# Two fused layers on one core: order of the work at block boundaries, around the gate products and at the last store

## The chip, the cores and the metric

The kernel runs on one core of a Trainium2 chip. The metric is the device time of one execution in microseconds (us), as the median of several runs. The engines of the core are TensorE (PE in the profile, matrix multiply; PEld is its weight load), VectorE (DVE), ScalarE (ACT), GpSimd (POOL) and SyncE (SP), which only issues transfers here.

## The reference

Two layers with a residual, on x of shape (2, 1024, 256), fp32.

```python
x = L0_attn_hidden_states
xn = _layernorm(x, axis=-1)
x = x + _L0_attn_ref(xn, ...) + _L0_ffn_ref(xn, ...)   # layer 0
xn = _layernorm(x, axis=-1)
x = x + _L1_attn_ref(xn, ...) + _L1_ffn_ref(xn, ...)   # layer 1
```

Layer 0 attention is a memory lookup: q = xn Wq, sigma = elu(q) + 1, sigma times four banks of memories, each divided by sigma times its norm and weighted by a softmax over banks, then Wo. Layer 0 FFN rounds its operands to 8-bit floats: gelu(x Wg0) * (x Wg1), times Wl. Layer 1 attention has 16 heads with a compressed key and value (64 wide), a rotary part, a causal mask and a softmax. Layer 1 FFN is silu(gate) * up, times down, where gate, up and down each have a low-rank term and eight low-rank experts, of which a router picks two per row.

## The kernel before, in words

The rows are worked on in four blocks n = 0 to 3 of 512 rows, in order: batch b = n // 2, half c = n % 2. A block has four tiles t of 128 rows. Each engine has its own instruction stream, written out by hand, and the engines meet at semaphores. For each block the order is layer0(n), layer1(n) up to the FFN, then the queries and the 16 heads of the attention, and the attention's output product is spread over layer0(n + 1).

The attention of a head goes by units u: three for c = 0, eight for c = 1. For each unit TensorE makes scores (L1729 to L1733) and adds the negated maximum (L1744, L1748), ACT takes the exponential twice, to bf16 and to fp32 (L728, L729, `exps`), DVE makes the low part as their difference (L1197, `p_low`), and TensorE multiplies by the values (L1765 to L1767, `values`), LAG = 3 units later. So the last three units' values of the last head come at the end, after the loop of the scores. In between stand the transposes of the next block's normalised rows (L1364, `transposes`, fp32, eight matmuls, written to banks 0 and 1). They read xn, which DVE writes (L822, `normalise_rows`, four instructions) from rstd, which POOL makes early in the attention. DVE does this in the last head's step at unit ROWS_SLOT[c], 1 for c = 0 and 5 for c = 1, behind that unit's p_low. ACT then casts the turned rows to XH (L588, `rows_high`), behind context_high (L740) when c = 0, and DVE makes XL (L885, `rows_low`) and the 8-bit copy (L891, semaphore xq8). With XH TensorE begins layer 0 of the next block (L1416, L1421).

In layer 0, TensorE makes gate and up products (`ffn0`, L1441), the normaliser (L1404), and the halves of the previous block's output tiles: `output(i)` is half i % 2 of tile i // 2, twelve matmuls of 128x256 (L1354 to L1356). ACT copies gate and up to bf16 (L608, L609). DVE makes the reciprocals, then `gelu_inner`. The reciprocals are spread over the partitions by two matmuls each (`spread(j)`, L1474 and L1475, banks 2 to 5), DVE multiplies (`weigh(j)`, L971), and TensorE sums (`combine(j)`, L1481). The order around them is

```python
pe.wait_ge(S["r_ready"], n + 1)
pe.wait_ge(S["up_copied"], n * 4 + 2)
for j in range(4):
    spread(j)
output(2, 3)
```

In layer 1 of block 0 the weights of later stages are made as well. DVE splits the last FFN block's weights (`last_block_weights`, L1040 to L1043) and then runs the router chain (L1057 to L1070), which ends in xaw (L1075); TensorE turns xaw (L1588), and ACT and DVE split it into ZH and ZL (L1089), for the experts' part `gate_up_experts`. The FFN block m has its gate in bank gate_bank(m) = 2, 0, 4, 2, 0, 4 and its up product in the next bank; hidden(m) (L1103, L1105) sets hf_ready, hidden_low(m) (L1112) sets hs_ready. After the experts of m = 2 to 5 TensorE makes one product each of value and output weights (L1347, prep_product(G + m - 2)) in banks 6, 7, 6 and 2; ACT rounds them to GH (L576) and DVE makes GL (L862, g_lo). The down products `down` sum in banks 6 and 7, so they wait for the third GL. SP stores each block's 512 rows with one transfer when the last tile's output is added (L877, out_added; L387), and ends when all are stored.

Of the kernel before, what the change touches and what calls it, by code (L numbers as in the profile page):

```python
# [11 lines left out]
NC = T // CH  # L12
# [9 lines left out]
MASKED = -1e30  # L22
RING = 4
LAG = 3
ROWS_SLOT = (1, 5)
GELU_C, GELU_S = 0.044677734375, 0.796875


# [9 lines left out]
def fused_two_layers(nc, x_in, const_in, wq0_in, wo0_in, mem_in, mnorm_in, mrow_in, bw_in, bwself_in,  # L38
# [6 lines left out]
    with ctx:  # L45
# [252 lines left out]
        def prep_bank(i):  # L298
            if i < WD:
                return ps[:, 0:2, :].rearrange("p b n -> p (b n)")  # L300
            return ps[:, (6, 7, 6, gate_bank(3))[i - G] if i >= G else (i - WD) % 2, :]

        def wd_blocks(j):
            return [(2 * j + a, FM[2 * j + a][1]) for a in range(2)]
# [42 lines left out]
        @block.sync  # L347
        def _(sp):
            def load(dst, src, name):
                sp.dma_start(dst, src).then_inc(ld[name], 16)  # L350

            def x_rows(b, c):
                return x_in[b, row(c), :].rearrange("(t p) d -> p t d", p=128)

            def out_rows(b, c):
                return out[b, row(c), :].rearrange("(t p) d -> p t d", p=128)


            load(const[:, 0:C_SEL], const_in[:, 0:C_SEL], "ident")
            sp.dma_start(xg[:, 0], x_rows(0, 0)).then_inc(x_loaded[0], 16)  # L360
            load(r_wq0, wq0_in.rearrange("(k p) n -> p k n", p=128), "wq0")
            load(mem[:, :, :], mem_in, "l0")
            load(r_wg.rearrange("p k g n -> p k (g n)"), wg_in.rearrange("(k p) g n -> p k (g n)", p=128), "wg")
            load(r_wl, wl_in.rearrange("(k p) n -> p k n", p=128), "wl")
            load(r_lora[0:72, :], lora_in, "lora")
            load(r_gu.rearrange("p k g n -> p k (g n)"), wgu_in.rearrange("(k p) g n -> p k (g n)", p=128), "gu")
            load(r_wd[:, 0:NM - 1, :], wd_in[0:(NM - 1) * 128, :].rearrange("(m p) n -> p m n", p=128), "wd")
            load(r_wd[0:FM[-1][1], NM - 1, :], wd_in[(NM - 1) * 128:DFF, :], "wd")
            load(r_kva, wkva_in.rearrange("(k p) n -> p k n", p=128), "tail")
            load(r_bgu, bgu_in, "tail")  # L370
            load(r_ad[:, 0:NM - 1, :], ad_in[0:(NM - 1) * 128, :].rearrange("(m p) n -> p m n", p=128), "tail")
            load(r_ad[0:FM[-1][1], NM - 1, :], ad_in[(NM - 1) * 128:DFF, :], "tail")
            load(r_bd[0:64, :], bd_in, "tail")
            load(r_wkT, wkT_in, "wq")
            load(r_wqT, wqT_in, "wq")
            load(ra[:, :, :], ra_in.rearrange("(k p) n -> p k n", p=128), "kva")
            load(kvw[:, :], kvw_in.partition_broadcast(128), "kva")
            load(ebias[:, :], ebias_in.partition_broadcast(128), "kva")
            sp.dma_start(xg[:, 1], x_rows(0, 1)).then_inc(x_loaded[1], 16)
            sp.wait_ge(S["act8_ready"], 4)  # L380
            load(r_wvT, wvT_in, "late")
            load(r_wo, wo_in.rearrange("(h p) n -> p h n", p=128), "late")
            load(r_wqr.rearrange("p k h n -> p k (h n)"), wqr_in.rearrange("(k p) h n -> p k (h n)", p=128), "late")
            for b in range(B):
                for c in range(NC):
                    sp.wait_ge(S["out_added"], (b * NC + c + 1) * TPC)
                    sp.dma_start(out_rows(b, c), xg[:, c]).then_inc(stored, 16)  # L387
                    if b + 1 < B:
                        sp.wait_ge(stored, 16 * (b * NC + c + 1))
                        sp.dma_start(xg[:, c], x_rows(b + 1, c)).then_inc(x_loaded[c], 16)  # L390
            sp.wait_ge(stored, 16 * B * NC)


        @block.gpsimd
# [387 lines left out]
        def _(dve):  # L782
# [262 lines left out]
            def layer1(n):  # L1045
                b, c = n // NC, n % NC
                for g in range(2):
# [2 lines left out]
                    linked(v.tensor_copy(XH[:, :, ts], xnT[:, :, ts]))  # L1050
                    v.tensor_tensor(XL[:, :, ts], xnT[:, :, ts], XH[:, :, ts], ALU.subtract) \
                        .then_inc(S["xsplit_ready"], 1)
                if n == 0:
                    last_block_weights()

                dve.wait_ge(S["th_ready"], n + 1)
                linked(v.tensor_scalar(th, th, 1.0, 0.5, ALU.add, ALU.mult))  # L1057
                linked(v.tensor_tensor(bi, th, ebias[:, :].unsqueeze(1).broadcast_to([128, TPC, E]), ALU.add))
# [14 lines left out]
                for g in range(2):  # L1073
                    a = token_major_all(4)[:, :, E + 64 * g:E + 64 * g + 64]
                    ins = v.tensor_tensor(xaw[:, :, 64 * g:64 * g + 64].rearrange("p t (e r) -> p t e r", e=E),  # L1075
                                          a.rearrange("p t (e r) -> p t e r", e=E), by_rank, ALU.mult)
                ins.then_inc(S["xaw_ready"], 1)

                dve.wait_ge(S["kvs_ready"], n + 1)
                linked(v.tensor_tensor(ksq, kvs[:, :, 0:64], kvs[:, :, 0:64], ALU.mult))  # L1080
# [219 lines left out]
        def _(pe):  # L1300
            mm = nc.tensor.matmul

            def prep_product(i):
# [18 lines left out]
                elif i < G:  # L1322
                    k, hh = (i - WQ) // 2, (i - WQ) % 2
                    if i < WQ + 2:
                        pe.wait_ge(prep_sum, i - 1)
                        pe.wait_ge(ld["wq"], 32)
                    else:
                        pe.wait_ge(wq_lo, i - WQ - 1)
                    for a in range(8):
                        h = 8 * hh + a  # L1330
                        last = mm(prep_bank(i)[:, 64 * a:64 * a + 64], r_wqT[:, h, 128 * k:128 * k + 128], r_wkT[:, h, :],
                                  start=True, stop=True)
                else:
                    j = i - G
                    if j == 0:
                        pe.wait_ge(ld["late"], 48)
                        pe.wait_ge(S["kvs_ready"], 1)
                    elif j == 1:
                        pe.wait_ge(S["ktl_ready"], 1)
                    elif j == 2:  # L1340
                        pe.wait_ge(g_lo, 1)
                    else:
                        pe.wait_ge(S["hf_ready"], 4)
                    for a in range(2):
                        for r in range(2):
                            h = 2 * (2 * j + a) + r
                            last = mm(prep_bank(i)[64 * r:64 * r + 64, a * D:a * D + D], r_wvT[:, h, :], r_wo[:, h, :],  # L1347
                                      start=True, stop=True)
# [39 lines left out]
            def layer0(n, prev, last_context=None):  # L1388
# [89 lines left out]
                def combine(j):  # L1478
# [2 lines left out]
                    mm(ps[:, 6 + g, :], mem[:, j, :], sn[:, j % 4], start=bank == 0, stop=bank == 3) \  # L1481
                        .then_inc(S["comb_done"], 1)

                pe.wait_ge(S["r_ready"], n + 1)
                pe.wait_ge(S["up_copied"], n * 4 + 2)
                for j in range(4):
                    spread(j)
                output(2, 3)
                prep(GU + 2)
                for j in range(8):  # L1490
                    if j == 6:
# [36 lines left out]
            def layer1(n):  # L1528
# [50 lines left out]
                gate_up(0)  # L1579
                if n == 0:  # L1580
                    pe.wait_ge(wq_lo, 4)
                    pe.wait_ge(last_block_split, 4)
                if n:
                    pe.wait_ge(S["out_added"], n * TPC)
                gate_up(1, sides=(0,))
# [14 lines left out]
                for m in range(2, NM):  # L1600
                    if m >= 3:
                        gate_up(m)
                    gate_up_experts(m)
                    if n == 0:
                        prep_product(G + m - 2)
                pe.wait_ge(S["ktl_ready"], n + 1)
                if n == 0:
                    pe.wait_ge(g_lo, 3)

                def both_halves(dst, high_over_low, high_twice, low_over_zero, stop):  # L1610

# [207 lines left out]
                if not c:  # L1819
                    turn_context(H // 2 - 2)  # L1820
                for u in range(NU - LAG, NU):
                    if u == NU - 1 and n + 1 < B * NC:
                        pe.wait_ge(S["max_ready"], jn(H - 1, NJ - 1) + 1)
                        transposes(2 * n + 2)
                    values(H - 1, 1, u)
# [108 lines left out]
```

## Time and profile before

| | |
|---|---|
| median of 3 runs | 954.75 us (954.21 to 958.86) |
| profiled execution, its time | 957.12 us |
| profiled execution, its span | 955.0 us |
| PE busy | 906.7 us, 95% of the span |
| DVE busy | 770.7 us, 81% |
| ACT busy | 558.1 us, 58% |
| POOL busy | 293.4 us, 31% |
| mean granted TensorE clock | 0.996 |

The span runs from the first to the last instruction. An engine's busy time adds its instructions. A granted clock of 1.00 is 2.4 GHz, 0.50 is 1.2 GHz. The records of matmuls overlap, because they are pipelined. The chain of work that ended last lies on TensorE for 83% of the span and on DVE for 8%.

### The profile page before, as it was taken

How to read it: one execution, taken by the hardware profiler on the slowest of the kernel's cores; microseconds unless marked ns; L12 is line 12 of the kernel's file. 1: busy time of each engine (PE TensorE's matmuls, PEld its weight loads, DVE VectorE, ACT ScalarE, POOL GpSimd, SP SyncE). 2: the span in 40 equal slices, each digit the busy share in tenths (PEclk: the TensorE clock that was granted, in tenths of full speed). 3: DMA queues.
4: the chain of work that ended last, by engine and by line, in shares of the span. 5: the costliest groups of instructions: out<-in, count | busy, mean ns of one | idle time of the engine just before them, and what ended most of it. 6: DMA issues, size and time to landing. Idle time of an engine off the chain costs nothing.

```text
span 955.0 us, 24475 instructions
## 1 busy us (share of the span) xinstructions
PE 906.7 (95%) x8897; PEld 608.9 (64%) x9018; DVE 770.7 (81%) x1650; ACT 558.1 (58%) x1122; POOL 293.4 (31%) x378
## 2 busy tenths in 40 slices
PE   3998899998999999999999999999899999999998
PEld 1475566776656567666666665677565756666676
DVE  4888678888785899999977867888878589899993
ACT  1453357775423577787865135778443357787873
POOL 1521067551012722223210107655000362323221
PEclk9999999999999999999999999999999999999999
DMA  9503000000010000000000100000000000000000
GB/s 324 200 21 134 2 1 1 1 0 1 1 45 1 2 1 1 0 0 0 1 1 1 45 2 1 2 0 1 1 1 23 1 1 2 1 0 0 0 1 23
DMA packets 12581, 20.18 MB, mean 21 GB/s; under 512 B 1708, under 2 KB 10908, under 8 KB 12004
## 3 DMA queue, kind: packets, MB, share of 16 engines
q1 hardware_dynamic: 11716, 17.84, 5.4%
q10 hardware_dynamic: 800, 1.45, 0.4%
q8 instruction: 44, 0.72, 0.3%
q14 instruction: 21, 0.17, 0.1%
HBM read 17.19 MB, written 2.10 MB: 20 GB/s over the span
## 4 chain that ended last, share of the span: by engine, by line
PE 83%; DVE 8%; ACT 3%; issue 3%; POOL 1%; DMA 1%; ACTq 0%; POOLq 0%; DVEq 0%
PE ps L1355 8%; PE ps L1354 8%; PE ps L1356 8%; PE ps L1730 6%; PE ps L1731 6%; PE ps L1709 6%; PE ps L1729 5%; PE ps L1748 5%; PE ps L1766 3%; PE ps L1765 3%; PE ps L1767 3%; PE ps L1673 3%; PE ps L1441 3%; PE ps L1481 2%; PE ps L1712 2%
## 5 line engine op out<-in xcount | busy, mean ns | idle before, releaser
L728 ACT ACTIVATE arena<-ps 128x512 bf16<-128x512 f32 (+1 forms) x352 | 183.3, 521 | 87.0 <-PE ps L1748 69.9
L1183 DVE TENSOR_REDUCE pm<-ps 128x1 f32<-128x512 f32 (+3 forms) x384 | 205.5, 548 | 23.9 <-PE ps L1709 10.5
L1197 DVE TENSOR_TENSOR arena<-ps,arena 128x512 bf16<-128x512 f32 (+1 forms) x352 | 203.6, 587 | 23.5 <-ACT ps L729 21.7
L729 ACT ACTIVATE ps<-ps 128x512 f32<-128x512 f32 (+1 forms) x352 | 182.8, 519 | 0.0
L1765 PE MATMUL ps<-LAT,arena 128*128 128x65 bf16 x1152 | 141.6, 193 | 2.8 <-DVE arena L1197 2.4
L1766 PE MATMUL ps<-LAT,arena 128*128 128x64 bf16 x1152 | 142.3, 195 | 0.0
L1767 PE MATMUL ps<-LAT,arena 128*128 128x65 bf16 x1152 | 140.7, 191 | 0.0
L1730 PE MATMUL ps<-arena,KTH 128*128 (+4 forms) x384 | 125.0, 326 | 1.9
L1731 PE MATMUL ps<-arena,KTL 128*128 (+4 forms) x384 | 123.4, 326 | 0.0
L1765 PEld LDWEIGHTS ps<-LAT,arena 128*128 128x128 bf16 x1152 | 109.0, 96 | 17.7 <-DVE arena L1197 3.7
L1766 PEld LDWEIGHTS ps<-LAT,arena 128*128 128x128 bf16 x1152 | 108.0, 97 | 17.8
L1729 PE MATMUL ps<-arena,KTH 128*128 (+3 forms) x348 | 111.4, 320 | 1.1 <-DVE arena L1197 0.7
L1767 PEld LDWEIGHTS ps<-LAT,arena 128*128 128x128 bf16 x1152 | 108.8, 99 | 0.0
L1709 PE MATMUL ps<-KTH,arena 128*128 128x512 bf16 (+3 forms) x332 | 104.2, 317 | 2.4 <-DVE pm L1183 0.6
L1748 PE MATMUL ps<-maxd,onesb 128*128 128x512 bf16 (+3 forms) x318 | 101.8, 320 | 1.1 <-POOL maxd L471 1.1
L492 POOL TENSOR_TENSOR arena<-arena,linv 128x256 f32<-128x256 f32 x64 | 39.2, 613 | 170.3 <-DVE linv L1202 168.9
L513 POOL TENSOR_TENSOR arena<-arena,const 128x256 f32<-128x256 f32 x64 | 46.5, 727 | 129.1 <-ACT arena L695 128.5
L695 ACT COPY arena<-ps 128x512 f32<-128x512 f32 x64 | 37.5, 585 | 59.8 <-PE ps L1356 59.8
L471 POOL TENSOR_TENSOR maxd<-identb,nm 128x512 bf16<-128x512 bf16 x32 | 33.3, 1039 | 94.0 <-DVE nm L1190 61.0
L1712 PE MATMUL ps<-maskb,identb 128*128 128x128 bf16 x256 | 55.9, 218 | 1.3
L406 POOL TENSOR_TENSOR rstd<-ve,nhalf 128x2 f32<-128x2 f32 x16 | 11.6, 732 | 140.5 <-DVE ve L1024 136.4
L1731 PEld LDWEIGHTS ps<-arena,KTL 128*128 128x128 bf16 x384 | 37.5, 98 | 26.8
(268 smaller groups left out, 2150.2 us busy)
## 6 DMA issues: line engine op xcount, KB each, us to landing
xg<-x_dram SPq DMA_DIRECT2D x4, 512.0 KB, 4.9
arena<-wg_dram SPq DMA_DIRECT2D x1, 2048.0 KB, 14.7
arena<-wqT_dram SPq DMA_DIRECT2D x1, 2048.0 KB, 11.5
arena<-wo_dram SPq DMA_DIRECT2D x1, 2048.0 KB, 9.2
out_dram<-xg SPq DMA_DIRECT2D x4, 512.0 KB, 2.9
arena<-wgu_dram SPq DMA_DIRECT2D x1, 1376.0 KB, 14.1
const<-const_dram ACTq DMA_DIRECT2D x1, 1088.0 KB, 12.1
arena<-wl_dram SPq DMA_DIRECT2D x1, 1024.0 KB, 18.5
```

The source lines that it names most:

```text
L728: nc.scalar.activation(PH[:, p, cols], s, ACT.Exp)
L729: nc.scalar.activation(s, s, ACT.Exp).then_inc(S["ph_ready"], 1)
L1183: v.tensor_reduce(pm[:, par, at:at + 1], ps[:, bank, 0:w], AX.X, ALU.max, negate=True) \
L1197: v.tensor_tensor(PL[:, p, cols], ps[:, score_bank(c, u), cols], PH[:, p, cols], ALU.subtract) \
L1709: last = mm(ps[:, bank, 0:w], query(QTH, h, t, t + 1), KTH[:, half * 512:half * 512 + w], start=True, stop=half < c)
L1729: mm(dst, KTH[:, key], qh, start=k == 0, stop=False)
L1730: mm(dst, KTH[:, key], ql, start=False, stop=False)
L1731: mm(dst, KTL[:, key], qh, start=False, stop=False)
L1748: last = mm(ps[:, score_bank(c, u), at:at + (TPC - t0) * 128], onesb[:, :], maxd[:, par, t0:TPC, :].rearrange("p t c -> p (t c)"), start=F ...
L1765: mm(dst[:, 0:65], PH[:, p, tok], LAT[:, j, 0:65], start=u == 0 and t == 0, stop=False)
L1766: mm(dst[:, 0:64], PH[:, p, tok], LAT[:, j, 65:129], start=False, stop=False)
L1767: last = mm(dst[:, 0:65], PL[:, p, tok], LAT[:, j, 0:65], start=False, stop=u == NU - 1 and t == TPC - 1)
```

## The change

Six edits, none of which adds or drops arithmetic.

1. The next block's rows are normalised in slot 0 of the last head, behind its first p_low (of the head before), for both c; and they are turned one unit of values earlier, ahead of unit 1 of 3 (c = 0) and ahead of unit 6 of 5 to 7 (c = 1).
2. output(2) stands ahead of the waits for the reciprocals and the copies and of the spread; output(3) stays behind the spread.
3. last_block_weights stands behind xaw on DVE, and TensorE's wait for it ahead of the experts of the last FFN block.
4. The third and fourth products of value and output weights go to banks 5 and 3 instead of 6 and 2. The third waits for hf_ready 3 instead of the first GL, and the down products wait for the second GL instead of the third.
5. The last block's rows are stored tile by tile, in four transfers of 128 KB, each when its tile is added.
6. The last wait of SP counts 7 stores instead of 4.

```diff
-ROWS_SLOT = (1, 5)
+ROWS_SLOT = (0, 0)
...
-            return ps[:, (6, 7, 6, gate_bank(3))[i - G] if i >= G else (i - WD) % 2, :]
+            return ps[:, (6, 7, 5, 3)[i - G] if i >= G else (i - WD) % 2, :]
...
             for b in range(B):
                 for c in range(NC):
+                    if (b, c) == (B - 1, NC - 1):
+                        for t in range(TPC):
+                            sp.wait_ge(S["out_added"], (b * NC + c) * TPC + t + 1)
+                            sp.dma_start(out_rows(b, c)[:, t], xg[:, c, t]).then_inc(stored, 16)
+                        continue
...
-            sp.wait_ge(stored, 16 * B * NC)
+            sp.wait_ge(stored, 16 * (B * NC + TPC - 1))
...
-                if n == 0:
-                    last_block_weights()
-
                 dve.wait_ge(S["th_ready"], n + 1)
...
                 ins.then_inc(S["xaw_ready"], 1)
+                if n == 0:
+                    last_block_weights()
...
                     elif j == 2:
-                        pe.wait_ge(g_lo, 1)
+                        pe.wait_ge(S["hf_ready"], 3)
...
+                output(2)
                 pe.wait_ge(S["r_ready"], n + 1)
                 pe.wait_ge(S["up_copied"], n * 4 + 2)
                 for j in range(4):
                     spread(j)
-                output(2, 3)
+                output(3)
...
                 if n == 0:
                     pe.wait_ge(wq_lo, 4)
-                    pe.wait_ge(last_block_split, 4)
...
+                    if n == 0 and m == NM - 1:
+                        pe.wait_ge(last_block_split, 4)
                     gate_up_experts(m)
...
                 if n == 0:
-                    pe.wait_ge(g_lo, 3)
+                    pe.wait_ge(g_lo, 2)
...
                 for u in range(NU - LAG, NU):
-                    if u == NU - 1 and n + 1 < B * NC:
+                    if u == NU - (1 if c else 2) - c and n + 1 < B * NC:
                         pe.wait_ge(S["max_ready"], jn(H - 1, NJ - 1) + 1)
                         transposes(2 * n + 2)
```

## Rows read from the trace of the kernel before

**Rows 1.** The page, busy time, share and count of each engine: TensorE
```profile
PE 906.7 (95%) x8897; PEld 608.9 (64%) x9018; DVE 770.7 (81%) x1650; ACT 558.1 (58%) x1122; POOL 293.4 (31%) x378
```
**Rows 2.** Waits of TensorE, grouped: waiter, releaser, us in total, times, longest
```profile
...
PE ps L1416 <- ACT XH L588: 3.2, 4, 0.9
...
PE ps L1765 <- DVE arena L1197: 2.4, 3, 1.0
PE ps L1474 <- ACT arena L609: 2.4, 3, 0.8
...
```
**Rows 3.** Timeline of TensorE, first boundary: start, us, [idle before, releaser]
```profile
...
219.03 0.20 PE L1765 MATMUL ps<-LAT,arena 128*128 128x65 bf16 x1 [0.72 <-DVE arena L1197]
...
219.41 1.07 PE L1364 MATMUL ps<-const,arena 128*128 128x128 f32 x8
...
221.44 0.38 PE L1416 MATMUL ps<-XH,wq0L 128*128 128x512 bf16 x1 [0.77 <-ACT XH L588]
...
```
**Rows 4.** Timeline of DVE, first boundary
```profile
...
216.40 0.69 DVE L1197 TENSOR_TENSOR arena<-ps,arena 128x512 bf16<-128x512 f32 x1 [1.11 <-ACT ps L729]
217.01 1.37 DVE L822 TENSOR_SCALAR arena<-xg,mv,rstd 128x256 f32<-128x256 f32 x4
...
```
**Rows 5.** Timeline of ACT, first boundary, and one row of the second
```profile
...
217.01 0.59 ACT L729 ACTIVATE ps<-ps 128x512 f32<-128x512 f32 x1
...
218.36 0.60 ACT L740 CAST arena<-ps 128x512 bf16<-128x512 f32 x1
220.08 1.07 ACT L588 CAST XH<-ps 128x512 bf16<-128x512 f32 x2 [1.11 <-PE ps L1364]
...
487.29 0.52 ACT L729 ACTIVATE ps<-ps 128x384 f32<-128x384 f32 x1
...
```
**Rows 6.** Timeline of TensorE, second boundary
```profile
...
489.56 0.20 PE L1765 MATMUL ps<-LAT,arena 128*128 128x65 bf16 x1 [0.96 <-DVE arena L1197]
...
492.11 0.38 PE L1416 MATMUL ps<-XH,wq0L 128*128 128x512 bf16 x1 [0.86 <-ACT XH L588]
...
```
**Rows 7.** Timeline of DVE, second boundary
```profile
...
488.95 1.08 DVE L1197 TENSOR_TENSOR arena<-ps,arena 128x384 bf16<-128x384 f32 x3
...
```
**Rows 8.** Timeline of TensorE, spread and combine of block 1
```profile
...
232.82 0.27 PE L1474 MATMUL ps<-arena,selb 128*128 128x256 bf16 x1 [0.80 <-ACT arena L609]
...
237.18 1.02 PE L1481 MATMUL ps<-arena,mem 128*128 128x512 f32 x2
...
```
**Rows 9.** Timeline of DVE, weigh(4) of block 1
```profile
...
238.68 0.69 DVE L971 TENSOR_TENSOR arena<-arena,ps 128x512 f32<-128x512 f32 x1 [0.17 <-PE ps L1475]
...
```
**Rows 10.** Timeline of TensorE, layer 1 of block 0
```profile
...
86.61 0.65 PE L1588 MATMUL ps<-const,arena 128*128 128x128 f32 x4 [0.96 <-DVE arena L1075]
...
109.65 0.27 PE L1354 MATMUL ps<-WDH,arena 128*128 128x256 bf16 x1 [2.73 <-issue]
...
```
**Rows 11.** Timeline of DVE, layer 1 of block 0
```profile
...
82.11 0.18 DVE L1057 TENSOR_SCALAR arena<-arena 128x32 f32<-128x32 f32 x1
...
88.65 0.68 DVE L1089 TENSOR_TENSOR arena<-ps,arena 128x512 bf16<-128x512 f32 x1
...
105.57 0.68 DVE L862 TENSOR_TENSOR GL<-ps,GH 128x512 bf16<-128x512 f32 x1
...
108.86 0.68 DVE L862 TENSOR_TENSOR GL<-ps,GH 128x512 bf16<-128x512 f32 x1
...
111.54 0.69 DVE L1112 TENSOR_TENSOR arena<-arena 64x512 bf16<-64x512 f32 x1 [0.68 <-ACT arena L671]
...
```
**Rows 12.** Windows: stretch, length, busy us (count), then granted clock, DMA share, GB/s
```profile
...
110.00:113.20 3.20, 3.20 (x18) 0.50 0.02 5
...
953.00:953.50 0.50, 0.00 (x0) 0.00 (x0) 0.00 (x0) 0.00 (x0) 0.00 (x0) 1.00 1.05 352
...
```
**Rows 13.** DMA issues: transfer, queue, count, KB each, median us to landing
```profile
...
out_dram<-xg SPq DMA_DIRECT2D x4, 512.0 KB, 2.9
...
const<-const_dram SPq DMA_DIRECT2D x1, 128.0 KB, 2.1
...
```

## The prediction

> **What bounds the kernel now.** I read the page first. TensorE is busy for 906.7 of 955.0 us [rows 1], so a change pays only where TensorE stands still, or where it runs slowly. The list of waits of TensorE, grouped, says where that is: four waits for the copy XH at L588, three for p_low (L1197), three for the gate copy at L609 [rows 2]. I then took the timeline of each engine around each of these places, and around the two large single waits of the first row block: 0.96 us before L1588 and 2.73 us before L1354 [rows 10]. The reader is to compare, at each place, when TensorE has nothing left to do and when the last thing it needs is there. A matmul's record is longer than its slot in the pipeline: neighbouring records of 128x256 start 0.109 us apart, those of 128x512 0.216 us, and I count in slots. The time after the last matmul is the fourth place: one store of 512 KB that lands 2.9 us (median) after its issue [rows 13].
>
> **Part 1: next rows normalised and turned earlier (three block boundaries).** Nothing is added: four L822 and eight L1364 move.
> First block into second (c = 0). After values(15, 0) TensorE waits until 219.03 for p_low(15, 1), because that stands behind the four L822 [rows 3, 4]; the 0.72 us of the row count from the modelled end of the last record, in slots it is empty from 218.15 on. Then come unit 1, the eight transposes (219.41 to 220.32), unit 2, and a wait until 221.44 for XH, which ACT copies from 220.08 to 221.15 [rows 3, 5].
> Afterwards the four L822 follow invert(13), which ends at 215.29, in DVE's idle 1.11 us before 216.40 [rows 4]. They need 1.29 us in slots, so p_low(15, 0) is some 0.2 us late and ends at 217.3; values(15, 0) starts only at 217.78, so this costs nothing. If that cover of 0.5 us were gone, it would cost 0.2 us. p_low(15, 1) then starts when its exponential ends (L729, 217.60 [rows 5]) and ends by 218.3, and p_low(15, 2) by 218.8. TensorE transposes from 218.15 to 219.06, inside its old wait, does units 1 and 2 until 219.6, and has no pl wait left. ACT starts on XH 0.67 us after the first transpose, as before (219.41 to 220.08), but not before its L740 ends (218.36 to 218.95 [rows 5]): 218.9. XH ends 1.07 us later, at 219.97, and the first L1416 follows 0.29 us behind it, as before: 220.26 against 221.44. Gain 1.2 us; twice (the third boundary's times are the same within 0.02 us). What is late next is XH again (0.6 us of wait stay). XL has to be there at 221.8 and is by 220.9; xq8 has to be there at 222.6 and is by 222.3.
> Second block into third (c = 1). The four L822 leave slot 5, where the last three p_low stood behind them, and go to slot 0, before a wait for ACT of 1.31 us. p_low(15, 5) then starts with its exponential's end (L729, 487.81 [rows 5], 1.1 us earlier than 488.95 [rows 7]). values(15, 5) follows at 488.45 instead of 489.56 [rows 6], transposes at 488.78 instead of 490.08, and XH and L1416 move with them: 490.81 instead of 492.11 [rows 6]. Gain 1.3 us.
> Sum of part 1: 3.7 us. Bounds: nothing if ACT's or DVE's order eats it, 3 x 1.6 = 4.8 us if both waits (0.72 and 0.77 [rows 3]) closed fully.
>
> **Part 2: output tile ahead of the spread (three times).** After output(1) TensorE waits until 232.82 for ACT's L609. The row gives 0.80 us; the last record of output(1) is 0.27 long in a slot of 0.109, so 0.97 us are empty [rows 8]. output(2) is 12 matmuls of 0.109 = 1.31 us and waits for nothing new. So the spread starts at 233.16, 0.34 later, ends 0.34 later, but only output(3) stands behind it, and the first combine (L1481) starts at 236.21 instead of 237.18 [rows 8]: the gain is the whole hole, 0.97 us. Does DVE keep up? It gets its first spread 0.34 later, so its four L971, output(0) and gelu_inner(1) end at 238.85 and weigh(4) starts there instead of at 238.68 [rows 9]. TensorE now comes to combine(4), which needs weigh(4), at 241.4, and weigh(7), which gates ffn0(2), is set by TensorE's last spread. The reserve is 1.8 us. 3 x 0.97 = 2.9 us. Bounds: 3 x -0.34 = -1.0 if DVE bound the stretch, 2.9 at the best.
>
> **Part 3: last_block_weights behind xaw (first block alone).** Its six small DVE instructions run from 80.79 to 82.07, and the router chain starts behind them at 82.11 [rows 11]. Behind the chain they let xaw end at 85.25 instead of 86.56, and L1588 can start as soon as TensorE is free, at 85.5 instead of 86.61 [rows 10]: 1.1 us. But DVE does the same work up to ZL (L1089, 88.65 to 89.33 [rows 11]), which gates gate_up_experts(0); TensorE comes there at 88.6 and waits for it, and starts at 89.42 instead of 89.79. So 0.4 us is left and 0.7 us becomes a new wait before L1354. The wait for last_block_split costs nothing in the new place: DVE is through at 86.5, TensorE is there after 104.
>
> **Part 4: weights in free banks.** TensorE is through with the fourth product at 106.9 and waits for the third GL (L862 from 108.86) until 109.65: 2.73 us [rows 10, 11]. Now it wants the second, there at 106.25 (start 105.57 [rows 11]). New for the third product is hf_ready 3, which the next gate_up wants anyway (98.0, against 102.8). The wait of 2.73 us goes. With it goes what came behind it: from 110.0 to 113.2 the granted clock was 0.50, 1.2 instead of 2.4 GHz [rows 12], and down((0, 1, 2)) took 5.59 us for 36 matmuls instead of 36 x 0.109 = 3.92: 1.67 us. TensorE had idled for 2.73 us just before; none of the shorter idles of rows 3, 6 and 8 is followed by a fall. Next late could be HL of the last block (L1112 at 111.54, so 112.2 [rows 11], 0.4 earlier with the rest): TensorE needs it at 106.53 + 3.92 + 60 x 0.029 = 112.2, when it is there at 111.8; and GL 4 is needed later still. So part 4 is 2.73 + 1.67 = 4.4 us. Bounds: 2.7 without the clock, 4.4 with it.
> On the clock the Trainium skill (TensorE: Matmul & The Clock Gate, Part 1) says that the array is at half rate by default and that how much runs so varies between runs of one kernel. The trace agrees on the two levels. Whether the timed executions before had this fall too, no row shows; if they had not, the time after would be higher by the clock's 1.67 us.
>
> **Part 5: four last stores.** L387 issues 512 KB at 951.6 after the last add; it lands some 2.9 us later [rows 13]. The DMA engines move its bytes at 352 GB/s [rows 12], so 512 KB take 1.5 us and the last 128 KB 0.4 us: 1.1 us less. The first three stores run under the last three L877, 1.31 us apart, more than the 0.38 us of an issue. The nearest row of 128 KB is a load of 2.1 us against 2.9 [rows 13]: 0.8. I take 1.0, as the store's own bytes are nearer; bounds 0.8 and 1.1.
> The Trainium skill (DMA: Bandwidth & Descriptors, Latency and other measured facts) puts a DMA's fixed cost at about 2 us, which speaks against small stores: with it my estimate of the last one would be 2.4 us and the gain 0.5 us.
>
> **Sum.** 3.7 + 2.9 + 0.4 + 4.4 + 1.0 = 12.4 us. The profiled execution took 957.12 us (span 955.0 and 2.1 around it), the median of the runs is 954.75, 0.25% lower. The span should come to 942.6, the median to 954.75 - 12.4 = 942.3.
>
> **The rivals.**
> A. Part 2 moves the wait instead of filling it: DVE, 0.34 late, becomes the bound of combine. For it: DVE had only 0.17 us of idle before weigh(4) [rows 9]. Against: the reserve worked out above. 12.4 - 2.9 - 1.0 = 8.5, 946.2 us.
> B. Part 1 gives nothing, because ACT or DVE meet XH no earlier, p_low(15, 1) being what counts. For: ACT is taken by L740 at that time. Against: ACT idles 1.11 us before XH now [rows 5]. 12.4 - 3.7 = 8.7, 946.0 us.
> C. The clock's 1.67 us don't come, since the fall isn't in the timed runs before or is in those after. For: it is one fall in one execution. Against: it follows the longest idle of the stretch. 944.0 us.
> D. Slower: the clock falls at the boundaries. Each boundary still has TensorE waiting around the fp32 transposes, and a fall costs half of the stretch that it covers. The one seen covered 3.2 us. To lose the 12.4 us, 25 us more would have to run at 1.2 GHz, over 8 us behind each of the three boundaries; for slower by 0.5% 34 us. At 12 us each it would be 954.75 - 12.4 + 18 = 960.4 us. Against: today's boundaries wait longer (0.72 and 0.77, 0.96 and 0.86) at full clock.
> E. Two parts fail together (A and B): 12.4 - 2.9 - 1.0 - 3.7 = 4.8, 950.0 us, just at the edge of no change.
>
> **How the numbers follow.** The forecast 0.70, A 0.07, B 0.07, C 0.10, D 0.02, E 0.04. Its own range is 940.8 to 943.8, the bounds of the sizes (part 1 up by 1.1, part 5 and the ZL wait by 0.3) with about 1 us for the median of few runs. The range reaches to A and B and a little over: 939.8 to 946.5 us. Within 0.5% (4.8 us) is about what measurement can't tell from no change: faster 0.94, same 0.04 (E and a bad A or B), slower 0.02 (D).
>
> **What would show it.** Part 1: no wait before L1765 at the boundaries, L1364 right behind unit 0 or 5, L588 within 0.7 us of it, and 0.6 to 0.9 us before L1416. Part 2: no wait before L1474, and combine at once behind output(3). Part 3: no wait before L1588, a new one of 0.7 us before the next L1354. Part 4: down at once behind L1347, clock 1.00 from 106 to 118. Part 5: four L387, the last landing 2 us after its issue. Wrong: a pause before L1481 (A), before L1416 as long as now with L1765 waits kept (B), a clock of 0.50 anywhere past 100 us (C, D).

## The result, and the profile after

| | before | after |
|---|---|---|
| median of 6 runs each | 955.53 us (954.21 to 958.86) | 943.77 us (941.31 to 945.93) |
| ratio of the times, 95% interval | | 0.9875 (0.9856 to 0.9895) |
| profiled execution: time, span | 957.12, 955.0 us | 945.3, 943.2 us |

The change is worth 11.8 us of the median; 942.3 was forecast, within 939.8 to 946.5. To see where it comes from I cut the span at instructions that are in every trace. In block 0 these are the start of the first router matmul (L1537 before, L1542 after), the start of the fourth and last product of value and output weights (L1347, L1351; "last product" below), and the first matmul of L1612 (L1618 after; "L1612" below). The last one comes 36 + 60 matmuls behind the start of the down products, so the clock behind the wait lies inside the stretch. At each boundary I cut from the turn of the last contexts ahead of the next rows (the four fp32 L1782, L1776 before) to the first combine, and at the end from the start of the last add of the output.

| stretch, us | before | after | gain | forecast |
|---|---|---|---|---|
| start to first router matmul | 78.10 | 78.94 | -0.84 | 0 |
| router to last product (part 3) | 27.74 | 27.35 | 0.39 | 0.4 |
| last product to L1612 (part 4) | 11.15 | 6.71 | 4.44 | 4.4 |
| boundary 1, turn of contexts to combine | 19.87 | 17.70 | 2.17 | 2.2 |
| boundary 2 | 28.52 | 26.21 | 2.31 | 2.3 |
| boundary 3 | 19.86 | 17.69 | 2.17 | 2.2 |
| last add to the end (part 5) | 3.80 | 2.53 | 1.27 | 1.0 |

From the router on the gain is 12.67 us (the stretch from the first router matmul to the last add shrinks by 11.40, the tail by 1.27), and the start gave 0.84 back. Inside a boundary the first matmul on XH parts the two causes: part 1 gives 1.21, 1.34 and 1.21 us ahead of it, part 2 gives 0.96, 0.97 and 0.96 us behind it.

The page of the kernel after shows the same busy time of TensorE as [rows 1], in a shorter span:
```profile
PE 906.7 (96%) x8897; PEld 609.0 (65%) x9018; DVE 771.0 (82%) x1650; ACT 558.1 (59%) x1122; POOL 293.0 (31%) x378
```
The waits of TensorE, grouped, after (line numbers are 4 to 6 higher now):
```profile
PE ps L1420 <- ACT XH L593: 2.3, 4, 0.8
PE ps L1445 <- ACT arena L614: 1.2, 4, 0.3
...
PE ps L1358 <- DVE arena L1093: 0.7, 1, 0.7
```
Against [rows 2] both groups of 2.4 us are gone, for p_low and for the gate copy; the group for XH has fallen from 3.2 to 2.3 us and stays; a wait of 0.7 us for ZL (L1093) is new, as part 3 foretold. One of the four waits for XH stands in block 0 (0.77 us, as before); at the boundaries they are 0.45, 0.68 and 0.45 us. Even these are too long by 0.22 us, because the traces of both kernels lack the first of the eight records on XH at each boundary (29 records in all, where 32 matmuls run). A trace that has all 32, of awake_start below, whose order at the boundaries is the same, shows for the first boundary
```profile
214.66 0.39 PE L1420 MATMUL ps<-XH,wq0H 128*128 128x512 bf16 x1 [0.23 <-ACT XH L593]
```
and 0.45 us at the second. Both kernels' traces lack the same record, so the gains are free of this. The boundary itself, in the timeline of TensorE, and then of DVE, ACT and POOL:
```profile
214.18 1.07 PE L1368 MATMUL ps<-const,arena 128*128 128x128 f32 x8
...
216.26 0.38 PE L1420 MATMUL ps<-XH,wq0L 128*128 128x512 bf16 x1 [0.45 <-ACT XH L593]
```
```profile
211.24 1.79 DVE L827 TENSOR_SCALAR arena<-xg,mv,rstd 128x256 f32<-128x256 f32 x4
212.95 1.74 DVE L1201 TENSOR_TENSOR arena<-ps,arena 128x512 bf16<-128x512 f32 x3
```
```profile
214.40 0.60 ACT L745 CAST arena<-ps 128x512 bf16<-128x512 f32 x1
214.87 1.10 ACT L593 CAST XH<-ps 128x512 bf16<-128x512 f32 x2
```
```profile
210.78 0.83 POOL L486 TENSOR_TENSOR arena<-maskb,pm 128x384 bf16<-128x384 bf16 x1
211.57 0.66 POOL L497 TENSOR_TENSOR arena<-arena,linv 128x256 f32<-128x256 f32 x1
```
L827 is where [rows 4] had DVE idle, the three p_low follow in one piece, the transposes start 0.84 us after the contexts' turn (L1782, 213.34), and ACT begins XH 0.69 us behind them. Spread and combine of block 1 no longer wait, against [rows 8]:
```profile
227.99 0.27 PE L1478 MATMUL ps<-arena,selb 128*128 128x256 bf16 x1
...
231.04 1.02 PE L1485 MATMUL ps<-arena,mem 128*128 128x512 f32 x2
```
Layer 1 of block 0, against [rows 10]: no wait before the turn of xaw (L1592), and the down products (L1358) follow the eight matmuls of the last product (L1351) without a wait:
```profile
86.34 0.60 PE L1592 MATMUL ps<-const,arena 128*128 128x128 f32 x4
...
106.29 1.08 PE L1351 MATMUL ps<-arena 128*64 128x256 f32 x8
107.31 0.28 PE L1358 MATMUL ps<-WDH,arena 128*128 128x256 bf16 x1
...
```
The 36 down matmuls end in 3.94 us (107.31 to 111.25), where [rows 12] has the clock at half. Windows of TensorE after: length, busy us (count), granted clock, DMA share, GB/s.
```profile
104.00:110.00 6.00, 6.00 (x46) 1.00 0.01 3
110.00:116.00 6.00, 6.00 (x107) 1.00 0.01 3
20.00:22.00 2.00, 0.99 (x8) 0.95 0.98 351
22.00:32.00 10.00, 9.17 (x21) 0.50 1.07 385
32.00:40.00 8.00, 8.00 (x41) 1.00 0.52 180
```
The last three show ten us at half clock from 22 on. The kernel before had a shorter such stretch there:
```profile
20.00:24.00 4.00, 2.13 (x13) 1.00 0.99 353
24.00:28.00 4.00, 2.98 (x9) 0.58 1.10 331
28.00:32.00 4.00, 4.00 (x17) 0.99 1.10 434
```
The 0.84 us is the net of this and of a second difference, which no edit touches: in the profile before, the first loads landed later. DVE waited 6.10 us for them, against 4.03 after, and TensorE's first matmul came 2.06 us later:
```profile
12.33 1.09 PE L1364 MATMUL ps<-const,arena 128*128 128x128 f32 x4 [12.33 <-DVE arena L822]
```
```profile
10.27 1.08 PE L1368 MATMUL ps<-const,arena 128*128 128x128 f32 x4 [10.27 <-DVE arena L827]
```
So between that matmul and the router the kernel after lost 2.9 us, and the late loads of the kernel before hide 2.06 of them.

And the tail: SP's four stores, and the DMA issues of the last 8 us, with KB each and median us to landing:
```profile
937.14 4.26 SPq L389 DMA_DIRECT2D out_dram<-xg  x4
```
```profile
out_dram<-xg SPq DMA_DIRECT2D x4, 128.0 KB, 1.7
```

### The profile page after: what moved, and what is told of

Same layout as the page of the kernel before. It is cut to its first block, busy times and chain, and to the rows that moved or that the text cites. A ratio compares the mean times of both kernels' runs of the same rounds, so it can differ in the third digit from the quotient of the medians.

```text
span 943.2 us, 24477 instructions
## 1 busy us (share of the span) xinstructions
PE 906.7 (96%) x8897; PEld 609.0 (65%) x9018; DVE 771.0 (82%) x1650; ACT 558.1 (59%) x1122; POOL 293.0 (31%) x378
## 4 chain that ended last, share of the span: by engine, by line
PE 85%; DVE 8%; ACT 3%; issue 2%; POOL 1%; DMA 0%; ACTq 0%; POOLq 0%; DVEq 0%
PE ps L1359 8%; PE ps L1358 8%; PE ps L1360 8%; PE ps L1736 7%; PE ps L1737 6%; PE ps L1715 6%; PE ps L1735 6%; PE ps L1754 5%; PE ps L1772 4%; PE ps L1773 3%; PE ps L1771 3%; PE ps L1679 3%; PE ps L1445 3%; PE ps L1485 2%; PE ps L1718 2%
## 5 line engine op out<-in xcount | busy, mean ns | idle before, releaser
L497 POOL TENSOR_TENSOR arena<-arena,linv 128x256 f32<-128x256 f32 x64 | 39.4, 616 | 166.5 <-DVE linv L1206 165.1
L411 POOL TENSOR_TENSOR rstd<-ve,nhalf 128x2 f32<-128x2 f32 x16 | 11.6, 734 | 135.2 <-DVE ve L1029 133.3
## 6 DMA issues: line engine op xcount, KB each, us to landing
const<-const_dram ACTq DMA_DIRECT2D x1, 1088.0 KB, 11.8
```

## The experiments

Twelve kernels ran, each beside the kernel before on the same chip. Their profiles, cut as above ("part 1" is the turn of the contexts to XH at boundaries 1, 2, 3, "part 2" is XH to the first combine):

| kernel | span | start | router to last product | last product to L1612 | part 1 | part 2 | tail |
|---|---|---|---|---|---|---|---|
| before | 955.0 | 78.10 | 27.74 | 11.15 | 4.13, 12.77, 4.12 | 15.74 | 3.80 |
| after | 943.2 | 78.94 | 27.35 | 6.71 | 2.92, 11.43, 2.91 | 14.78 | 2.53 |
| no_rows_early | 947.3 | 79.32 | as after | as after | 4.13, 12.77, 4.13 | 14.79 | as after |
| no_tile_ahead | 942.9 | 75.84 | as after | as after | as after | 15.75 | as after |
| old_banks | 945.5 | 76.83 | 27.34 | 11.16 | as after | 14.79 | as after |
| old_banks_awake | 949.9 | 82.84 | 27.34 | 9.47 | as after | 14.79 | as after |
| one_store | 945.0 | 79.47 | as after | as after | as after | as after | 3.79 |
| router_last | 940.2 | 75.63 | 27.74 | 6.71 | as after | 14.79 | as after |
| turn_first | 940.0 | 76.99 | 27.35 | 6.71 | 2.48, 11.12, 2.48 | 14.78 | as after |

"As after" is within 0.1 us. The stretches of the other five kernels stand with their experiments. Where a trace has the first record on XH, part 1 is 0.22 us shorter and part 2 as much longer; their sums are free of that, and all rows of this table lack it.

**no_rows_early**: part 1 alone undone.
```diff
-ROWS_SLOT = (0, 0)
+ROWS_SLOT = (1, 5)
...
-                    if u == NU - (1 if c else 2) - c and n + 1 < B * NC:
+                    if u == NU - 1 and n + 1 < B * NC:
```


> The changed kernel with part 1 undone (slots 1 and 5, rows turned ahead of the last unit). My theory: part 1 is worth 1.2, 1.3 and 1.2 us at the three block boundaries, so the span is 3.7 us longer than that of the changed kernel from 100 us on, and the waits of TensorE for p_low (L1201 in its numbering) of 0.72, 0.96 and 0.72 us are back. Rival (the wait for XH is all that counts and is worth what the list of waits shows as lost, 0.3 us each): 1 us longer.


Measured: 946.81 us (945.27 to 949.4), ratio to before 0.9906 (0.9874 to 0.9937). From the first router matmul to the last add it takes 865.41 us against 861.68: 3.73 us, all of it ahead of XH. The waits of p_low are back:
```profile
PE ps L1420 <- ACT XH L593: 3.2, 4, 0.9
PE ps L1771 <- DVE arena L1201: 2.4, 3, 1.0
```
Part 1 is worth 3.7 us, also with all the other parts in place.

**turn_only** and **slot_only**: before, with one half of part 1 each, only the second line of that diff, or only the first (rows in slot 0).


> The kernel before with the transposes one unit earlier alone, slots 1 and 5 as before. By the order of work: first and third boundary 1.2 us each, the whole of part 1 there, because the rows are ready at 218.4 of the old times when TensorE turns them from 218.15 on; second boundary only 0.2 us, since values(15, 5) still waits behind the four instructions: 2.6 us in all. Rival (both halves of the edit are needed at each boundary): under 1 us.

> The kernel before with the slots 0 and 0 alone; the rows are turned ahead of the last unit as before. By the order of work: first and third boundary 0.7 us each (p_low(15, 1) no longer behind the four normalising instructions), second 1.1 us, 2.5 us in all. Rival (only the place of the transposes counts): nothing.


Measured: turn_only 952.21 us, slot_only 958.21 us, one run each (the kernel before, beside them, 955.6). From the contexts' turn to the combine, turn_only takes 18.65, 28.27, 18.65 us, a gain of 1.22, 0.25, 1.21 (2.68 together); slot_only 19.23, 27.53, 19.22, a gain of 0.64, 0.99, 0.64 (2.27). The halves overlap: 2.68 + 2.27 is more than the 3.76 of both. For c = 0 the earlier turn does it all alone (1.22 of 1.21); normalising early gives 0.64 alone and adds nothing once the turn is ahead of the last p_low. For c = 1 the slot gives the larger share, 0.99 of 1.34, since there the transposes stood behind the p_low that stood behind the normalised rows; it takes both halves for the whole. slot_only's long time is not from its edit: its clock was at half from 62 to 79 us, and its start took 83.06 us.

**no_tile_ahead**: part 2 alone undone.
```diff
-                output(2)
                 pe.wait_ge(S["r_ready"], n + 1)
...
-                output(3)
+                output(2, 3)
```


> The changed kernel with part 2 undone (output(2) behind the spread). My theory: the hole of 0.97 us before the spread is back three times and the first combine moves 0.97 us later each time, 2.9 us in all. Rival (DVE bound combine, the hole was partly moved): under 1.5 us in all.


Measured: 945.0 us (944.1 to 945.69), ratio 0.9887 (0.9853 to 0.9922); 864.54 us from router to last add, 2.86 more than after. The span alone (942.9 against 943.2) would have said that part 2 gives nothing: this execution had 3.1 us less at the start. The hole of [rows 8] is back three times:
```profile
PE ps L1478 <- ACT arena L614: 2.4, 3, 0.8
```

**old_banks**: part 4 alone undone.
```diff
-            return ps[:, (6, 7, 5, 3)[i - G] if i >= G else (i - WD) % 2, :]
+            return ps[:, (6, 7, 6, gate_bank(3))[i - G] if i >= G else (i - WD) % 2, :]
...
-                        pe.wait_ge(S["hf_ready"], 3)
+                        pe.wait_ge(g_lo, 1)
...
-                    pe.wait_ge(g_lo, 2)
+                    pe.wait_ge(g_lo, 3)
```


> The changed kernel with part 4 undone (products 3 and 4 in banks 6 and 2, down waits for the third GL). My theory: the wait of 2.7 us before the down products is back, and behind it the granted clock falls to 0.50 for some 3 us, which costs 1.7 us more: 4.4 us. Rival 1 (the fall belongs to that one execution, not to the wait): 2.7 us and clock 1.00 behind the wait. Rival 2 (the fall was shared with the router's order, part 3): also 2.7 us.


Measured: 948.14 us (946.5 to 951.54), ratio 0.9936 (0.9912 to 0.996). The stretch is 4.45 us longer, 866.15 us from router to last add (4.47 more). Its wait, and the clock behind it:
```profile
PE ps L1358 <- issue: 2.7, 1, 2.7
```
```profile
104.00:120.00 16.00, 13.27 (x155) 0.89 0.01 2
```

**old_wait_awake** (before with filler matmuls in that wait) and **old_banks_awake** (old_banks with the same). The filler is twelve matmuls of ones into bank 5, which nothing reads:
```diff
                 if n == 0:
+                    stay_awake(5, 12)
                     pe.wait_ge(g_lo, 3)
```


> The kernel before with twelve matmuls that nobody reads (128x512, bank 5, 2.59 us in slots) put into the wait for the third GL; nothing else changed. My theory: the wait for GL stays (down starts at the same time after the fourth product, 2.7 us), but the clock stays at 1.00 and the 36 down matmuls take 3.92 instead of 5.59 us: 1.7 us shorter in this stretch. Rival (the fall has nothing to do with the idle time): the clock falls all the same and the stretch is as long as before.

> The kernel after with part 4 undone, as the earlier run of the old banks (948.14 us, timed), but with 12 filler matmuls in the 2.7 us wait for the gate copy. Theory (the wait costs 2.73 us and the fall of the clock behind it 1.67 us, in the timed executions too): last gate product to z about 9.5 us instead of 11.16 and a median 1.7 us below that of the old banks, near 946.5. Rival (the fall is in the profiled executions but in few of the timed ones): the profiled stretch is 9.5 us but the median stays near 948.1. Second rival (the filler does not keep the clock up): 11.2 us with a clock of 0.50 somewhere in it.


Measured: old_wait_awake 952.47 us in one run, last product to L1612 9.47 us, 1.68 less than before. old_banks_awake 945.88 us (944.46 to 952.01), ratio 0.9883 (0.9861 to 0.9905), the same stretch 9.47 us, 1.69 less than old_banks. The same window in both, in this order in two traces:
```profile
104.00:120.00 16.00, 16.00 (x173) 1.00 0.00 1
```
```profile
104.00:120.00 16.00, 15.95 (x160) 1.00 0.01 2
```
By the profiles alone this is not settled, because slot_only has the bare wait, and its clock did not fall behind it:
```profile
60.00:80.00 20.00, 20.00 (x103) 0.57 0.55 185
104.00:120.00 16.00, 13.28 (x134) 1.00 0.01 2
```
Its stretch took 9.48 us: the bare wait without a fall costs just what the filled wait costs, so the 1.67 us are the clock's alone. The fall followed the bare wait in three of four profiled executions (before, turn_only, old_banks).

How often it came in the timed ones can be read from the mean granted clock of each; 3.2 us at half clock lower the mean over the span by 0.0017. The mean holds the start's fall too, and that varies: the kernel after, without the wait, has 0.998, 0.996 and 0.995 in its six. So the counts have to tell. With the bare wait the mean was 0.996 or 0.993 in all seven of old_banks, and 0.993 to 0.997 in the 27 executions of the kernel before that ran beside these twelve kernels (0.997 in two, at 952.14 and 954.09 us): never 0.998, which 14 of the 21 executions of kernels without this wait and without filler have. With the filler it was 0.998 in four of five of old_banks_awake (the fifth, 0.989, is the profiled one, with 17 us at half clock from 61 us on, unrelated to the wait). The medians of old_banks and old_banks_awake, not timed side by side, differ by 2.3 us, the 1.67 of the clock with the scatter of the runs. Both terms of part 4 were therefore in nearly all the timed runs before; the two at 0.997 may have lacked the fall.

**router_last**: part 3 alone undone, as far as DVE goes; TensorE's wait for the split stays in its new place.
```diff
+                if n == 0:
+                    last_block_weights()
                 dve.wait_ge(S["th_ready"], n + 1)
...
                 ins.then_inc(S["xaw_ready"], 1)
-                if n == 0:
-                    last_block_weights()
```


> The kernel after with part 3 undone: DVE makes the six small instructions of last_block_weights ahead of the router chain again. My theory (part 3 gives 0.4 us, the rest of its 1.1 us becomes a wait for ZL): from the first router matmul to the last gate product 27.7 us instead of 27.35, TensorE waits about 1 us before the transposes of xaw, and the 0.7 us of wait before the split of ZL is gone or below 0.2. Rival (the whole 1.1 us is won and the ZL wait is another stall): 28.4 us. Second rival (nothing is won): 27.35 us. The boundaries, the spread and the tail are as in the kernel after.


Measured: 942.34 us in one run. From the router to the last product it takes 27.74 us, 0.39 more than after, and the 0.7 us before ZL's split are no longer in the list of waits; in the timeline stands in their place
```profile
84.15 0.65 PE L1592 MATMUL ps<-const,arena 128*128 128x128 f32 x4 [0.96 <-DVE arena L1079]
```
Of the 0.96 us of the wait that is removed, 0.39 is gained and the rest returns as the wait for ZL.

**one_store**: part 5 alone undone, one transfer of 512 KB.


> The changed kernel with part 5 undone (one last store of 512 KB). My theory: from the start of the last add to the end of the span 1.1 to 1.2 us more than in the changed kernel. Rival (a store's fixed cost rules): 0.5 us or less.


Measured: 947.1 us in one run; from the last add to the end 3.79 us against 2.53, so 1.26 us. The transfer of 512 KB landed in 2.9 us, one of 128 KB in 1.7.

**awake_start**: after, with filler in the two waits of block 0's start, to take away the fall of the clock from 22 us on.
```diff
                     pe.wait_ge(ld["l0"], 48)
+                    stay_awake(7, 8)
                     normaliser()
+                    stay_awake(7, 5)
                     pe.wait_ge(gates_quantised, 1)
```


> The changed kernel with 8 and 5 matmuls that nobody reads (bank 7) in the two waits of TensorE at 19 to 23 us of block 0, one ahead of the normaliser, one ahead of the first gate and up products. The six timed runs of the changed kernel lie in two groups, 941.3 to 942.2 (mean clock 0.996 to 0.998) and 945.3 to 945.9 (0.995), and the profiled one has clock 0.50 from 22 to 32 us. My theory: a fall of the clock in these idle stretches, of a length that varies, makes the difference of 4 us. With the waits filled all runs have a clock of 0.998 or more, and lie within 1 us of each other at 941 or below. Rival 1 (the fall comes from what precedes 20 us): two groups as before. Rival 2 (the filler runs at half clock and delays the normaliser): all runs near 943 or above.


Measured: 942.29 us (941.41 to 944.14), ratio 0.9854 (0.9831 to 0.9877). In the profiled execution the clock is at 1.00 from 20 to 40 us but at half from 45 to 48, behind a wait of 1.34 us that it had not had before. The mean clock was 1.000 in three runs and 0.998 in the two slowest (943.89, 944.14). None was above 945, where three of six of the kernel after were; the two weren't timed side by side. So the filler shortens the fall or moves it; the theory holds in part.

**turn_first** and **turn_first_awake**: the wait for XH that is left, attacked once more. The rows are turned ahead of the last three units for both c, and for c = 0 ACT and DVE do the rows ahead of the contexts of the last pair of heads but one (context_high, context_low of H // 2 - 2).
```diff
-                    if u == NU - (1 if c else 2) - c and n + 1 < B * NC:
+                    if u == NU - LAG and n + 1 < B * NC:
...
+                if n + 1 < B * NC:
+                    rows_high(n + 1)
                 if not c:
                     context_high(H // 2 - 2)
-                if n + 1 < B * NC:
-                    rows_high(n + 1)
```
(rows_low ahead of context_low on DVE likewise.) turn_first_awake has the filler of awake_start besides.


> The kernel after, with the eight fp32 transposes of the next rows one value unit earlier again at every boundary (ahead of the last three units), and with the parts of context(6) moved behind the row copies on ACT and DVE where c = 0. Theory (XH's copy behind the transposes is what the boundary still waits for, 0.4 to 0.8 us each time): the stretch from turn_context(6) to the first combine shrinks from 17.70, 26.21 and 17.69 us by 0.4, 0.3 and 0.4 us, and the median by about 1 us to 942.7. Rival (the wait for XH is only exchanged for one for context or p_low): less than 0.2 us at each boundary, the median as the kernel after.

> The same, and 13 filler matmuls around the normaliser of the first block's start. Theory: the 1 us of the boundaries and the upper executions (about 945) of the kernel after gone: a median near 941.3, all executions within about 2.5 us. Rival (the filler only moves the fall of the clock at the start to the next wait): a median near that of turn_first and some executions 3 to 4 us above the lowest.


Measured: turn_first 941.84 us (941.56 to 942.14), ratio 0.9841 (0.9822 to 0.986); turn_first_awake 942.29 us (941.39 to 942.89), ratio 0.9849 (0.9829 to 0.9869). Each boundary is shorter by what was expected, 0.44, 0.31 and 0.44 us in turn_first, 860.46 us from router to last add, 1.22 less than after. Of the four waits for XH two are left, of 0.77 us in block 0 and 0.41 at the second boundary:
```profile
PE ps L1422 <- ACT XH L593: 1.2, 2, 0.8
```
On the clock it is less clear. turn_first's four runs lie within 0.6 us of 941.85, which is also where the three fastest of the kernel after lie (941.31, 941.67, 942.24); the two weren't timed side by side. That turn_first beats the kernel before is shown; that it beats the kernel after is shown in the trace alone. The filler added to it gives nothing: its runs are 0.5 us above, within the scatter.

## Why the prediction was right, point by point

**Part 1**, 3.7 forecast, 3.76 in the trace, 3.73 by the kernel without it. The order of events came as worked out, with XH as the wait that stays. That wait was put at 0.6 us (0.6 to 0.9 as the sign to look for); the trace shows 0.45, 0.68 and 0.45, and 0.22 less where the first record is there. The 0.29 us between XH's end and the first L1416 had that missing record in them, on both sides of the sum, which is why the gain came out right all the same. One size in it was off without consequence: four normalising instructions were put at 1.29 us in slots (1.37 by [rows 4]) and took 1.79 in their new place, 1.67 at the second boundary. The cover of 0.5 us that the prediction named took it up. Which half of the edit gives the gain was not asked in the prediction; the runs show that it is the turn for c = 0 and mostly the slot for c = 1. Rival B (no gain) is refuted.

**Part 2**, 2.9 forecast, 2.9 in the trace and 2.86 by the kernel without it. The whole hole was gained, so DVE's reserve before combine(4) was there and rival A is refuted, as is E.

**Part 3**, 0.4 forecast, 0.39 measured, with the new wait of 0.7 us before ZL at its place. What counted was the next thing late, not the 1.1 us at the place of the edit.

**Part 4**, 4.4 forecast, 4.44 in the trace and 4.45 by the kernel without it: 2.73 of wait and 1.67 of clock. The second term rested on one fall in one execution, the forecast's weakest leg. That the fall was there in most timed executions, the prediction could not know, and said so; in this the 4.4 was a good bet and no derivation. The term is now shown by two kernels with filler in the wait, by slot_only, and by the mean clocks of the timed runs. Rival C is refuted for the median; for a single execution it can be true (slot_only).

**Part 5**, 1.0 forecast, 1.27 in the trace, 1.26 by the kernel without it. The term was sized too low, and its bounds, 0.8 to 1.1, missed as well: the last 128 KB landed in 1.7 us, where 2.1 was the nearest row and about 1.8 was what bytes at 352 GB/s gave. The gain is the difference of the landings, 2.9 - 1.7 = 1.2. The estimate that the prediction made from the Trainium skill (DMA: Bandwidth & Descriptors, Latency and other measured facts), 2.4 us for a store of 128 KB and a gain of 0.5, is refuted by the row.

**The sum** came to 12.67 us, against 12.4. The parts add up: undone one at a time they give back 3.73 + 2.86 + 0.35 + 4.47 + 1.26 = 12.67 us between the first router matmul and the end (0.35 is router_last, 862.03 against 861.68 us to the last add). The median moved by 11.8, because the prediction took the start as the same in every execution. It isn't. The kernel after has three executions near 941.7 us, with mean clocks of 0.996 to 0.998, and three near 945.7, all with 0.995; the profiled one, 945.3 us, is of the upper three and has the long fall of the clock (22 to 32 us). The six of the kernel before lie near 955.0 (four) and 958.8 (two), which would make a gain of 13.2 us from group to group. But its 27 executions beside the twelve kernels above, 952.1 to 958.6 us with a median of 955.94, have six between 956.75 and 957.16, so two groups are not shown for it; the profiled one, 957.12 us, lies between as well, with a short fall and late loads. The 0.9 us between 12.67 and 11.8 lie in the start or in the scatter: the executions of one kernel lie some 4 us apart, and a median of six moves with that. More than this isn't shown, nor what makes the fall long or short.

Some of the closeness of 942.3 to 943.77 is luck. The median before, 954.75 of three executions, came out 0.8 us higher with six (955.53); part 5 gave 0.27 us more than its term, the start took 0.84 back in the profile, and the result lies at the upper end of the prediction's own range of 940.8 to 943.8.

**Rival D** (a fall at the boundaries) did not occur: in all fourteen profiles the granted clock is 1.00 from 114 us to the last store, all three boundaries included.

## What to carry to other kernels

Price a removed wait by what is late next, not by its own length: here 0.96 us gave 0.39, while the three of 0.97 us before the spread and the one of 2.73 us before the down products, with nothing late behind them, gave all of theirs. A stall of TensorE of some us is worth asking what the clock does behind it, in every run's mean clock and not in the profiled execution alone. Where the start of a kernel scatters by 4 us, compare stretches between the same two instructions, since spans and medians of few runs can't tell parts of 1 us.

## What the runs showed of the hardware

**The start's clock.** In all twelve profiles without filler at the start the clock falls to 0.50 between 20 and 25 us, behind a wait of TensorE of 1.9 to 2.4 us (L1404 before, L1408 after), for 3 us in nine and 10 us in three. The three (after, no_rows_early, one_store) took 78.94 to 79.47 us to the first router matmul, the others of the changed order 75.63 to 76.99, leaving out old_banks_awake. The length of the wait doesn't tell them apart: 2.06 to 2.14 us ahead of the long falls, 1.87 to 2.39 ahead of the short ones. Twice, in slot_only and in old_banks_awake, it was also at half from 61 us on for 17 us, with TensorE busy before and during it (20.00 of 20 us in the window above), at a cost of about 7 us (an estimate from their starts, 83.06 and 82.84 us, against 75.84 in no_tile_ahead). Other executions of the same work ran it at 1.00. So idle time isn't the only thing that precedes a fall; what does here stays open.

**Normalising beside GpSimd.** The four DVE instructions of 128x256 fp32 took 404 or 405 ns each in [rows 4], with GpSimd idle. After, at the first boundary, two of them took 526 and 699 ns, while GpSimd ran L486 and L497 (210.78 to 212.23), and the other two, behind it, 401 and 403; at the second one took 703 ns, beside L486 (474.58 to 475.62), the others 402 to 404. The Trainium skill (SBUF — State Buffer, SBUF: two separate sides) says that DVE's two-port instructions and GpSimd's share one port pair as an exclusive lock, so that one of them waits for the whole of the other. The 0.3 us more of one instruction fits that. Against it stands that beside GpSimd's small L411 (128x2 fp32, 259.80 to 260.59) the L827 that began at 259.95 took 407 ns and was not held up. So running side by side is not enough by itself; no run here separates the lock from another cause.
